# The causal mask of the maximum pass: from TensorE matmuls to a fused VectorE instruction

**Profile.** One profiled execution on the slowest core, in us unless ns is written; L12 is line 12 of the kernel. 1 busy time (PEld: TensorE's weight loads), 2 busy tenths in 40 slices (PEclk: granted clock), 3 DMA queues, 4 the chain that ended last, 5 costly groups with the idle time before them and its releaser, 6 DMA issues.

```text
span 715.0 us, 12924 instructions
## 1 busy us (share of the span) xinstructions
PE 505.2 (71%) x3745; PEld 301.6 (42%) x3745; DVE 470.2 (66%) x1239; ACT 286.0 (40%) x509; POOL 388.5 (54%) x516
## 2 busy tenths in 40 slices
PE   1637979898998989989989886320023998987500
PEld 1213535555555546555545432110011666766400
DVE  6669556877788797688875702568775564551177
ACT  1520636665665656656665653010000232222223
POOL 4480246484375763756645563179006577777544
PEclk9979989999999999999999998565555999999955
DMA  7067712414425144251340010501001222222544
GB/s 210 15 181 193 226 44 62 139 25 94 118 46 152 20 93 122 43 146 33 70 141 8 22 19 20 135 15 7 0 0 35 69 80 75 82 78 82 155 121 118
DMA packets 68718, 58.93 MB, mean 82 GB/s; under 512 B 14132, under 2 KB 62004, under 8 KB 68340
## 3 DMA queue, kind: packets, MB, share of 16 engines
q1 hardware_dynamic: 65592, 51.71, 28.2%
q0 software_dynamic: 3072, 6.49, 3.1%
HBM read 32.12 MB, written 26.06 MB: 81 GB/s over the span
## 4 chain that ended last, share of the span: by engine, by line
PE 47%; DVE 16%; issue 12%; DMA 8%; POOL 8%; SPq 6%; ACT 2%; DVEq 1%; POOLq 0%; ACTq 0%
PE S L523 9%; PE S L477 8%; PE S L498 7%; PE S L532 5%; PE S L452 4%; PE S L479 3%; PE S L699 3%; POOL PT L1048 2%; DVE rope L1363 2%; PE S L690 2%; POOL acc_scr L1056 2%; SPq L275 2%; SPq L363 2%; DMA den_scr<-Y 1%; DMA RB<-rden_scr 1%
## 5 line engine op out<-in xcount | busy, mean ns | idle before, releaser
L1178 DVE TENSOR_REDUCE nmx<-S 128x1 f32<-128x512 f32 (+3 forms) x352 | 205.4, 631 | 69.1 <-PE S L479 66.8
L754 ACT ACTIVATE PT<-S 128x512 f32<-128x512 f32 x320 | 169.0, 598 | 67.3 <-PE S L498 67.1
L920 POOL TENSOR_SCALAR_AFFINE_SELECT PT<-PT 128x256 f32<-128x256 f32 x256 | 95.2, 410 | 129.4 <-ACT PT L754 129.4
L477 PE MATMUL S<-Kt,Qt 96*128 96x512 bf16 (+3 forms) x512 | 128.0, 310 | 24.8 <-DVE nmx L1178 12.7
L498 PE MATMUL S<-Qt,Kt 98*128 98x512 bf16 (+3 forms) x512 | 94.8, 304 | 15.2 <-issue 6.8
L479 PE MATMUL S<-causal,identb 128*128 128x128 bf16 x512 | 99.1, 224 | 0.0
L1048 POOL DMA_INDIRECT PT<-h_scr,Qt x48 | 50.4, 1050 | 58.4 <-issue 51.9
L523 PE MATMUL S<-PT,V 128*32 128x512 f32 (+3 forms) x1056 | 79.6, 443 | 3.0 <-POOL PT L920 3.0
L477 PEld LDWEIGHTS S<-Kt,Qt 96*128 96x128 bf16 x512 | 51.1, 100 | 69.0 <-DVE nmx L1178 27.8
L498 PEld LDWEIGHTS S<-Qt,Kt 98*128 98x128 bf16 x512 | 43.1, 100 | 51.9 <-ACT PT L754 16.7
L1056 POOL DMA_INDIRECT acc_scr<-PT,Qt x48 | 49.8, 1038 | 19.4 <-issue 13.4
(11 more groups left out here) (184 smaller groups left out, 714.9 us busy)
## 6 DMA issues: line engine op xcount, KB each, us to landing
qk_scr<-parts SPq DMA_DIRECT2D x32, 192.0 KB, 2.8
Qt<-qk_scr SPq DMA_DIRECT2D x32, 192.0 KB, 3.2
Kt<-qk_scr SPq DMA_DIRECT2D x32, 192.0 KB, 3.5
qk_scr<-parts SPq DMA_DIRECT2D x32, 128.0 KB, 2.8
acc_scr<-RB SPq DMA_DIRECT2D x16, 256.0 KB, 3.7
V<-in_w SPq DMA_DIRECT2D x16, 256.0 KB, 3.1
RB<-rden_scr SPq DMA_DIRECT2D x36, 64.0 KB
h_scr<-h SPq DMA_DIRECT2D x9, 256.0 KB, 3.6
```

What stands on the lines that cost most here:

```text
L477: pe.matmul(bank[:, e * w:e * w + w], Qt[0:TROWS, par, g % 2, g // 2, P * qt:P * qt + P], Kt[0:TROWS, par, g // 2, 0:w], start=True, stop= ...
L754: act.activation(o, bank if k < 2 else bank.rearrange("p (h n) -> p h n", h=2), ACT.Exp, scale=SCALE)\
L920: pool.affine_select(out=blocks, in_=blocks, compare_op=ALU.is_ge, fill=0.0, base=0, pattern=[[0, 2], [1, P]], channel_multiplier=-1).then ...
L1178: dve.tensor_reduce(nmx[:, hf, qt, o + 1 - heads:o + 1], S[:, EXP_BANKS + n % MAX_BANKS, 0:heads * w].rearrange("p (e n) -> p e n", e=head ...
```

**Starting point.**

| | before |
|---|---|
| time, median of 3 runs | 718.0 us (717.44 to 718.69) |
| time of the profiled execution | 716.79 us |
| its span | 715.0 us |
| TensorE busy | 505.2 us (71%) |
| VectorE busy | 470.2 us (66%) |
| ScalarE busy | 286.0 us (40%) |
| GpSimd busy | 388.5 us (54%) |
| reductions of the maximum pass, L1178 | x352, 205.4 us, mean 631 ns |
| their score matmuls, L477 | x512, 128.0 us, mean 310 ns |
| their mask matmuls, L479 | x512, 99.1 us, mean 224 ns |

**Computes.**

```python
h = _layernorm(x) * (1 + ca) + sa
q, k, v = split(h @ Wq.T + bq), split(h @ Wk.T + bk), split(h @ Wv.T + bv)
q, k = apply_rope(q), apply_rope(k)
att = jnp.einsum('bhqd,bhkd->bhqk', q, k) / math.sqrt(hd)
att = jax.nn.softmax(jnp.where(mask, att, -jnp.inf), axis=-1)
x = x + ga * (jnp.einsum('bhqk,bhkd->bhqd', att, v) ... @ Wo.T + bo)
x = x + gb * moe(_layernorm(x) * (1 + cb) + sb)      # 8 experts, top 2, capacity 768
```

**Patch.** The matmul with the mask is gone from the maximum pass. VectorE runs one `tensor_tensor_reduce` for each head of a job: it adds the last w columns of a constant `future` (zeros, then the causal triangle; 128 x 512 in bf16) to the scores, writes the sums back over the scores in PSUM, and accumulates their maximum into `mx`. The maximum is no longer negated there; `split_max` negates it in a reduction over an axis of one element and in a fused multiply and subtract. It writes both parts in the order of `mx`, where before it changed the order of the heads.

```diff
@@ max_scores (TensorE)
                     for e, g in enumerate(heads):
-                        pe.matmul(bank[:, e * w:e * w + w], Qt[0:TROWS, par, g % 2, g // 2, P * qt:P * qt + P],
-                                  Kt[0:TROWS, par, g // 2, 0:w], start=True, stop=False)
-                        mm = pe.matmul(bank[:, e * w + w - P:e * w + w], identb[:, :], causal[:, :], start=False, stop=True)
+                        mm = pe.matmul(bank[:, e * w:e * w + w], Qt[0:TROWS, par, g % 2, g // 2, P * qt:P * qt + P],
+                                       Kt[0:TROWS, par, g // 2, 0:w], start=True, stop=True)
                     mm.then_inc(s["job_ps"], 1)
@@ maxima (VectorE)
                     dve.wait_ge(s["job_ps"], NJ * b + n + 1)
-                    dve.tensor_reduce(nmx[:, hf, qt, o + 1 - heads:o + 1],
-                                      S[:, EXP_BANKS + n % MAX_BANKS, 0:heads * w].rearrange("p (e n) -> p e n", e=heads), axis=AX_X, op=ALU.max,
-                                      negate=True).then_inc(s["job_free"], 1)
+                    dve.nop(nofuse=True)
+                    for e in range(heads):
+                        block = S[:, EXP_BANKS + n % MAX_BANKS, e * w:e * w + w]
+                        at = o + 1 - heads + e
+                        ins = dve.tensor_tensor_reduce(block, block, future[:, T - w:T], 1.0, NEG, ALU.add, ALU.max,
+                                                       accum_out=mx[:, hf, qt, at:at + 1])
+                    ins.then_inc(s["job_free"], 1)
@@ split_max (VectorE)
-                m = nmx[:, hf].rearrange("p q (j h) -> p q h j", h=2)
-                hi = mpart[:, hf, :, 0, :].rearrange("p q (h j) -> p q h j", h=2)
-                lo = mpart[:, hf, :, 1, :].rearrange("p q (h j) -> p q h j", h=2)
                 c = Chain("msplit", 4 * b + 2 * hf)
-                c.link(dve.tensor_copy(hi, m))
-                c.step(dve.tensor_tensor(lo, m, hi, ALU.subtract))
+                c.link(dve.tensor_reduce(mpart[:, hf, :, 0, :], mx[:, hf].unsqueeze(3), axis=AX_X, op=ALU.max, negate=True))
+                c.step(dve.scalar_tensor_tensor(mpart[:, hf, :, 1, :], mx[:, hf], -1.0, mpart[:, hf, :, 0, :], ALU.mult, ALU.subtract))
```

More of the change, by code:

```diff
@@ L104, in adaln_moe_block @@
         identb = sb("identb", [P, P], BF16)
-        causal = sb("causal", [P, P], BF16)
+        future = sb("future", [P, T], BF16)
         sameb = sb("sameb", [P, P], BF16)
@@ L136, in adaln_moe_block @@
         V = sb("V", [P, 2, QT * H, 32])
-        nmx = sb("nmx", [P, 2, QT, 8])
+        mx = sb("mx", [P, 2, QT, 8])
         mpart = sb("mpart", [P, 2, QT, MROWS, 8], BF16)
@@ L257, in _ @@
             for tile, name in ((wq4[:, :, :], "wq4"), (bq4[:, :], "bq4"), (wv[:, :], "wvT"), (identb[:, :], "identb"),
-                               (causal[:, :], "causal"), (sameb[:, :], "sameb"), (boc[:, :], "bo"), (wr[:, :], "wr")):
+                               (future[:, :], "causal"), (sameb[:, :], "sameb"), (boc[:, :], "bo"), (wr[:, :], "wr")):
                 sp.dma_start(tile, d[name]).then_inc(s["w_in"], 16)
@@ L1556, in shape_constants @@
     causal = np.where(p[None, :] > p[:, None], np.float32(NEG), np.float32(0.0))
-    return cst, np.eye(P, dtype=np.float32), causal, same
+    return cst, np.eye(P, dtype=np.float32), np.concatenate([np.zeros((P, T - P), np.float32), causal], axis=1), same
 NCLEAR = 13
```

**Estimate beforehand.** TensorE was taken to set the pace before; afterwards VectorE's 43 us plus 2 us of waiting makes 45 to 46 us a batch, about 1.2 more, +10 us over eight batches: 728 us, 8 times in 10 between 702 and 762.

**After the run.** New time over old: 1.0095, so slower.

| | before | after |
|---|---|---|
| time, median of 4 runs | 717.83 us (717.44 to 718.69) | 723.62 us (723.1 to 728.83) |
| ratio, with its 95% interval | | 1.0095 [1.0048, 1.0142] |
| span of the profiled execution | 715.0 us | 721.4 us |
| TensorE busy | 505.2 us | 494.8 us |
| VectorE busy | 470.2 us | 492.6 us |

A forecast was written before the change was run, and what follows sets the result against it.

The forecast's parts named there:

- What TensorE is relieved of: Maximum pass: 64 mask matmuls a batch go, at 0.06 us each by distance of starts, relieving TensorE of about 3.8 us.
- What VectorE takes on: Maximum pass: 16 fused instructions instead of 11 for four heads, 7.4 against 6.1 us, +5.2 us a batch on VectorE.
- The length of a batch: Between about 130 and 395 us the kernel was said to repeat a batch every 44 to 45 us.
- TensorE's need of 44.4 us: TensorE's time for a batch before the change, said to fall from about 44.4 to 40.7 us.
- VectorE's need of 43 us and waits of 2 us: Each batch: VectorE's need rises from 38.1 to about 43 us, plus about 2 us waiting, giving 45 to 46 us.
- The splitting of the maxima: VectorE's shorter splitting of the maxima was to give back a few tenths of a us a batch.
- Over eight batches, +10 us: About 1.2 us more a batch, taken over eight batches, gives +10 us and 728 us.
- The strongest way to the other side: Hidden reads and three banks smoothing both engines: a batch takes 42 us, kernel near 702 us; chance of faster 0.27.
- 4.5 us more in eight: Bank write back or accumulator costs each of 64 passes another 0.07 us: 4.5 us a batch, kernel near 760 us.

**Why the prediction came out right, and which of its steps were off.**

The main cause of the measured slowdown, 717.83 to 723.62 us, is that VectorE's new work costs more than TensorE's mask matmuls gave. With the mask matmuls left out and nothing put in their place the kernel took 702.8 us, 14.6 less than before; with VectorE's half alone, the mask matmuls kept, it took 734.3 us, 16.9 more. Part of VectorE's price isn't the passes but a gap of 1.7 us at each of the two jumps back of its longer loop. It takes the place of a gap of 3.4 us that TensorE had there before: the two batches with the jump were together 4.8 us longer than two of the others before, and 5.1 us after. With VectorE's loop written out, the ratio of the changed kernel to before was 1.0022 [0.9986, 1.0057] in place of 1.0095 [1.0048, 1.0142].

The forecast was 728 us and slower. Its direction and its outline held: TensorE gives less than its mask matmuls' busy time, VectorE takes on more than that, and the two hold each other up. That the size came so near is partly luck, as VectorE's work was put too high, its waiting too low, and the gap at the jump was not foreseen.

- **What TensorE is relieved of.** The prediction took 0.06 us for a mask matmul listed as 0.22 us, 3.8 us a batch, because the next matmul starts that much later. The busy time was rightly not used: 99.1 us of mask matmuls were worth 14.6 us. But 3.8 us a batch was also too much as a gain: the batches without the jump fell from 45.2 to between 44.2 and 44.7 us with the mask matmuls gone and VectorE as before. Most of TensorE's relief there turned into waits for banks; its wait for a reduction grew from 12 to 30 us between 120 and 400 us (weight loads, by the lists of waits). The larger part of the relief in its trace, 6.2 of 8.3 us over five batches, came where the prediction hadn't looked, at the two jumps, where a gap of 3.4 us on TensorE was gone.
- **What VectorE takes on.** Forecast were starts 0.27, 0.40, 0.53 and 0.66 us apart for 128, 256, 384 and 512 keys, from a line through two other instructions, and 1.3 us more for four heads. Measured were 0.25, 0.38, 0.52 and 0.61 to 0.65 us, about 1.0 us more. The read of the accumulator was hidden as assumed, and the write back into PSUM can have cost no more than the 0.05 us or so by which a fused pass is longer than a plain reduction of the same width. This term was over-sized by 0.3 us for four heads, 1.2 us a batch, as much as the whole forecast loss of a batch.
- **The length of a batch.** The prediction read 44 to 45 us. From residual to residual it is 45.2 us, and 47.4 to 47.7 with the jump: the stretch looked at was cut short of one batch. Its sum hung on the difference, so little came of it: forecast 1.2 us a batch, measured 0.93 on average over five (46.14 to 47.07). TensorE's need of 44.4 us is neither the busy time, 42.59, nor the length, 44.60, of that stretch, no row gives it, and less 3.8 it is 40.6 and not 40.7.
- **VectorE's need of 43 us and waits of 2 us.** The 38.08 us that the need starts from hold a copy that lasted 3.65 us beside GpSimd's work; a batch without one has 36.05. In the changed kernel VectorE is busy 39.04 of 46.54 us in a batch without the jump, and TensorE 41.23 (41.25 and 40.38 of 45.68 us in the one batch where VectorE has an instruction of 3.11 us). The two engines do hold each other up through three banks, as said, but VectorE was busy for about 39 us rather than 43 and stood idle for 4.4 to 7.5 us rather than 2. The two errors offset each other.
- **The splitting of the maxima** was to give back a few tenths a batch. The kernel before with the new splitting alone took 717.1 us against 717.4, ratio 0.9991 [0.9959, 1.0023]: nothing that can be measured.
- **Over eight batches, +10 us.** The last two distances between residuals changed by 0.4 us together, as the maximum pass runs ahead and ends there; five batches gave 4.6 us and the start 1.4. The mis-sized terms are the passes, the waits and this factor; +10 us was forecast and +5.8 measured.
- **What wasn't in the prediction at all** is the fetch of instructions. With 16 passes in place of 11, and a no-operation in front of each job, VectorE's loop is fetched again (11 packets against 2 between 160 and 280 us, on the queue taken to be its own), and VectorE stands still for 1.7 us at each jump. One plain reduction for each head, with no mask, shows it by itself: 712.2 us against 702.8 with one for each job, the batches without a jump within 0.9 us of each other either way, each batch with a jump 2.5 us longer.
- **The strongest way to the other side**, a gain to about 702 us with a batch of 42 us, would have needed VectorE to cost nothing: 702.8 us is the time with TensorE's half alone, and even there a batch took 44.2 to 44.7 us. By its own sum 2.6 us less in eight batches would be 697 us, and 4.5 us more in eight on top of 728 would be 764, where it wrote 702 and 760.
- **The granted clock**, of which the prediction forecast no change, was 0.99 before and 0.96 after between 120 and 400 us. It isn't the main cause: with TensorE's half alone it was 0.96 too, in a kernel 14.6 us faster. It may hold a share: without the jump, the changed kernel's batch at 1.00 took 45.7 us and the two at 0.96 took 46.5 and 45.9, where those of before, all at 1.00, took 45.2. The runs don't separate the two.

What the Trainium skill states of this, in "Runtime: NRT & Kernel Launch", section "Instruction fetch mechanics": an engine's instruction memory holds 32 KiB for most engines and 128 KiB for TensorE, it is filled in blocks, and a taken branch to a page outside the current two-page window forces a fetch before execution goes on. The traces agree on where the gaps lie: at the jump back, on the engine whose queue fetches inside the loop (3.4 us on TensorE before, 1.7 us on VectorE after). Why the same TensorE program was fetched again in the trace of before, and not in that of the kernel with the new splitting alone, they don't show.

What stays open: the two halves add up to +2.3 us by their medians and measured +5.8 together (+0.4 and +6.8 by their ratios to before). With VectorE's half alone TensorE has its own gap at the jump (3.5 and 4.6 us), which can cover VectorE's; in the changed kernel VectorE's stands alone. That would explain the rest, but it was only argued. That writing out TensorE's loop took its gap away and didn't make the kernel before faster (ratio 1.0031 [1.0003, 1.0059]) wasn't explained: TensorE waited for the rows of maxima there, which come late for a reason not found.

**What to carry to other kernels.**

Work moved from one engine to the other is priced on both by the distance of starts, and its worth is asked of each half by itself: here one half brought 14.6 us and the other cost 16.9. Where two engines stand within a few us of each other in a batch, don't count on the relief of one in full: of about 3.8 us taken from TensorE 0.5 to 1.0 us came through in a batch without the jump. Before a busy time is used as an engine's need, look for an instruction in it that was held up: here a stretch with one such copy showed 38.1 us where a batch without one shows 36.1. Count what a change adds to the loop body of an engine, too: instructions that hardly cost time in a batch (16 in place of 11) came with a gap at every turn of the loop, to be read in the gaps with the releaser "issue" at the jump and in the packets of the instruction queues.

**What the runs showed of the hardware.**

An accumulating pass over PSUM with a bf16 operand and a write back into the bank is followed by the next after 0.61 to 0.65 us for 512 elements, as fast as a two-operand pass without an accumulator (0.66 us); the 138 ns of the read are hidden.

In the trace of before, three of the 16 copies of 128 x 32 elements in the splitting last 3.4 to 3.7 us, the others 0.17 to 0.93 us. The one at 250.80 us lasts 3.65 us, to 254.45; GpSimd works from 249.45 without a pause and its last instruction ends at 254.42. The other two long copies end at 209.15 and 346.85 us, and GpSimd's runs there at 209.12 and 346.81:

```profile
250.80 3.65 DVE L1189 CAST mpart<-nmx 128x32 bf16<-128x32 f32 x1
```

```profile
249.45 1.29 POOL L903 TENSOR_TENSOR rope<-rope 128x512 f32<-128x512 f32 x1
...
253.23 1.19 POOL L907 TENSOR_TENSOR rope<-rope,parts 128x512 f32<-128x512 f32 x1
```

In the changed kernel the second instruction of the splitting, from 255.30 us, lasts 3.11 us to 258.41, and GpSimd's run ends at 258.36. By the Trainium skill, "SBUF — State Buffer", section "SBUF: two separate sides", VectorE and GpSimd share one pair of ports under an exclusive lock, which VectorE needs for an instruction in a two-port mode or with two inputs from SBUF, and the loser is blocked for the whole instruction of the other. The trace agrees in that all four long instructions end within 0.05 us of the end of GpSimd's work, behind several of its instructions and not one; the other copies, of 0.17 to 0.93 us, were not held so, and why these were isn't shown. It cost nothing that can be measured here: in the kernel with the new splitting alone no instruction of the splitting lasts longer than 0.66 us, and the time was the same (717.1 against 717.4 us).
